# A five-stage graph and expert network, rebuilt as one block of woven streams

**Trace summary.** One profiled execution on the slowest core, in us unless ns is written; L12 is line 12 of the kernel. 1 busy time (PEld: TensorE's weight loads), 2 busy tenths in 40 slices (PEclk: granted clock), 3 DMA queues, 4 the chain that ended last, 5 costly groups with the idle time before them and its releaser, 6 DMA issues. The chain is left out here.

```text
span 1395.6 us, 31921 instructions
## 1 busy us (share of the span) xinstructions
PE 935.4 (67%) x6504; PEld 823.0 (59%) x6507; DVE 886.7 (64%) x3643; ACT 657.7 (47%) x1992; POOL 786.7 (56%) x1170
## 2 busy tenths in 40 slices
PE   4999998177999999936666778327799887000000
PEld 3999998156999999924555556215778776000000
DVE  4888886794444444426899988698455554366555
ACT  1455555195555555526788878139344443000000
POOL 2343443005655556368888882000888885787885
PEclk9999999557999999966899987555899999555555
DMA  4523221001222222224523221000333335233332
GB/s 136 160 77 80 85 80 35 4 0 41 70 68 68 68 66 66 58 60 145 154 85 86 86 83 50 23 0 0 80 98 98 97 93 77 76 83 86 88 86 71
DMA packets 142920, 103.53 MB, mean 74 GB/s; under 512 B 27664, under 2 KB 132624, under 8 KB 142736
## 3 DMA queue, kind: packets, MB, share of 16 engines
q1 hardware_dynamic: 125712, 67.74, 17.0%
q0 software_dynamic: 17152, 35.16, 10.1%
HBM read 71.90 MB, written 30.93 MB: 74 GB/s over the span
## 5 line engine op out<-in xcount | busy, mean ns | idle before, releaser
L986 ACT ACTIVATE b_e_hidT<-b_e_hidT_ps,experts_b 128x128 f32<-128x128 f32 x544 | 155.4, 369 | 108.5 <-PE b_e_hidT_ps L967 107.1
L932 POOL DMA_INDIRECT b_e_x<-xln_rows,b_e_index x136 | 132.3, 972 | 59.9 <-issue 57.7
L932 POOL DMA_INDIRECT d_e_x<-xln_rows,d_e_index x144 | 139.2, 967 | 23.8 <-POOL d_e_index L930 17.4
L1064 POOL DMA_INDIRECT cc_y<-b_y_rows,cc_index x128 | 129.3, 1010 | 35.5 <-issue 32.9
L957 PE MATMUL b_e_y_ps<-experts_W,b_e_hidT 128*128 x1088 | 146.7, 278 | 3.0 <-ACT b_e_hidT L986 1.5
L1064 POOL DMA_INDIRECT lc_y<-d_y_rows,lc_index x128 | 126.5, 988 | 36.6 <-issue 32.2
L986 ACT ACTIVATE d_e_hidT<-d_e_hidT_ps,experts_b 128x128 f32<-128x128 f32 x288 | 90.2, 364 | 118.7 <-PE d_e_hidT_ps L967 109.0
L967 PE MATMUL b_e_hidT_ps<-b_e_xT,b_e_W 128*128 128x128 f32 x1088 | 145.2, 277 | 0.0
L1004 DVE TENSOR_TENSOR b_e_y<-b_e_y_ps,experts_b 128x128 f32<-128x128 f32 x136 | 39.7, 292 | 153.8 <-PE b_e_y_ps L957 153.8
L957 PEld LDWEIGHTS b_e_y_ps<-experts_W,b_e_hidT 128*128 128x128 f32 x1088 | 132.1, 192 | 8.1 <-issue 7.1
L967 PEld LDWEIGHTS b_e_hidT_ps<-b_e_xT,b_e_W 128*128 128x128 f32 x1088 | 134.0, 194 | 0.0
(11 more groups left out here) (273 smaller groups left out, 2656.9 us busy)
## 6 DMA issues: line engine op xcount, KB each, us to landing
d_y_rows<-d_e_y SPq DMA_DIRECT2D x144, 64.0 KB
b_y_rows<-b_e_y SPq DMA_DIRECT2D x136, 64.0 KB
a_adj<-in_adj SPq DMA_DIRECT2D x32, 256.0 KB, 3.0
c_adj<-in_adj SPq DMA_DIRECT2D x32, 256.0 KB
xs<-in_x SPq DMA_DIRECT2D x32, 128.0 KB, 2.1
experts_W<-in_L_ffn_W SPq DMA_DIRECT2D x16, 256.0 KB
xln_rows<-ag_xln SPq DMA_DIRECT2D x32, 128.0 KB
experts_W<-in_L_ffn_w SPq DMA_DIRECT2D x16, 256.0 KB
```

The lines of the kernel that those rows point to most:

```text
L932: pool.indirect_dma_start(x[:, j.slot], None, xln_dram, bass.IndirectOffsetOnAxis(ap=index[:, u:u + 1], axis=0)).then_inc(x_in[j.slot], 16)
L986: op = act.activation(hidT[:, h.pair, P * k:P * k + P], hidT_ps[h.pair][:, P * k:P * k + P], ACT.Gelu if gelu else ACT.Relu, bias=c.b1[:, ...
L1064: pool.indirect_dma_start(self.y[:, g.pair, n], None, self.y_dram, bass.IndirectOffsetOnAxis(ap=self.index[:, g.pair, n:n + 1], axis=0)).t ...
```

**Old kernel.**

- median of 3 runs: 1396.67 us (1396.09 to 1398.71)
- span of the profiled execution: 1395.6 us
- TensorE matmul busy: 935.4 us, 67%
- VectorE busy: 886.7 us, 64%
- GpSimd busy: 786.7 us, 56%
- ScalarE busy: 657.7 us, 47%
- DMA: 103.53 MB, mean 74 GB/s

**Computes.**

```python
x = x + gnn_mlp(layernorm(x), adj)     # (eps*x + adj@x) @ W1 + b1, RMS norm over 512, silu, @ W2 + b2
x = x + moe_gelu(layernorm(x))         # 8 experts, hidden 512, top 2 of the gate, softmax of the two
x = x + graph_attention(layernorm(x), adj)
#   Xp = x@W_a ; A = Xp@Xp^T / (mag_i * mag_j) ; leaky(-0.2) ; masked by adj > 0 ; softmax ; elu(att@x + bias)
x = x + norm(y + moe_relu(y)) * gamma + beta     # y = layernorm(x); 16 experts, hidden 256, top 2
```

**Patch.** The kernel becomes one block without loops or barriers between stages. Each engine's program is the merge of many streams (one for each graph, chunk of tiles or stage); a table of planned times, the "clocks", sets only the order in which the pieces of the streams are laid down on an engine. Semaphores hold what must wait.

Each routed layer is cut into chunks of tiles, 20, 20, 24 for Gelu and 20, 20, 12, 12 for Relu, each routed by itself. A chunk of T tiles has 2T + E - 1 expert tiles, so 149 for Gelu and 188 for Relu. The one-hot matrices are gone: once a row's slot is known, an indirect DMA scatters it from SBUF to that slot in DRAM (buffers are zeroed first), and the experts load two tiles with a plain DMA. W1 of each tile comes by DMA straight from the weights in DRAM, at an address from a register; each engine loads its expert's offset once per tile instead of once per eight. Attention of the graphs of one Gelu chunk is woven with the Gelu and Relu expert tiles of other chunks; the Exps of two graphs stand together. Attention sends a Relu of the scores to ScalarE and folds 1/mag into Exp's scale, the broadcasts of 1/rms and 1/mag are transposes, and the first layer's norm moves from VectorE to ScalarE. Constants are made while the first graphs run; the last combination of a chunk can run before later chunks are done.

```diff
-                    col = bass.ds(a.n * G + g, 1)
-                    dve.tensor_scalar(is_row[:, a.slot, g], c.iota_row_bf[:, 0:P], row_f[:, col], None, ALU.is_equal)
-                    op = dve.tensor_scalar(is_tile[:, a.slot, g], c.iota_row_bf[:, 0:NT], tile_f[:, col], None,
-                                           ALU.is_equal)
...
-                pool.indirect_dma_start(x[:, j.slot], None, xln_dram,
-                                        bass.IndirectOffsetOnAxis(ap=index[:, u:u + 1], axis=0)
-                                        ).then_inc(x_in[j.slot], 16)
...
-                    dve.tensor_copy(W1[:, t.pair], c.W1[:, bass.ds(e * F, F)]).then_inc(W1_done, 1)
...
+def weave(*streams):
+    due = [[next(stream, None), n, stream] for n, stream in enumerate(streams)]
+    due = [entry for entry in due if entry[0] is not None]
+    while due:
+        entry = min(due, key=lambda d: (d[0], d[1]))
+        entry[0] = next(entry[2], None)
+        if entry[0] is None:
+            due.remove(entry)
...
+    def __init__(self, start, *stretches):
+        self.at = [start]
+        for count, each in stretches:
+            for _ in range(count):
+                self.at.append(self.at[-1] + each)
...
+        self.NT = 2 * T + layer.E - 1
+        self.x_dram = x_dram[0:self.NT * P, :]
+        self.y_dram = y_dram[0:self.NT * P, :]
...
+    def sync_load(self, sp, chunk, clock):
+        for q, (m, count) in enumerate(chunk.loads(), self.first_load[chunk.number]):
+            yield clock[max(0, m - 6)]
+            if m == 0:
+                sp.wait_ge(self.scattered[chunk.number], chunk.T * 2 * 16)
+            if q >= self.RING:
+                sp.wait_ge(self.x_turned, self.last_of[q - self.RING] + 1)
+            b = q % self.RING
+            sp.dma_start(self.x[:, 2 * b:2 * b + count],
+                         chunk.x_dram.rearrange("(n p) d -> p n d", p=P)[:, m:m + count]).then_inc(self.x_in[b], 16)
...
+        for m in range(-2, NT + 1):
+            yield clock[m + 2]
+            if m == -2:
+                before_first(pe)
+                pe.wait_ge(layer.experts_in[0], 16 * layer.PARTS)
+            if 0 <= m < NT:
+                self.tensor_hidden(pe, layer, base + m)
+            self.load_offset(mybir.EngineType.PE, pe, 1, chunk, m + 2)
+            if m >= 1:
+                self.tensor_project(pe, layer, base + m - 1, self.offset[mybir.EngineType.PE, base + m - 1])
+            if m + 2 < NT:
+                self.tensor_turn(pe, base + m + 2)
...
+    def sync_W1(self, sp, chunk, clock):
+        layer = chunk.layer
+        for m in range(chunk.NT):
+            n = chunk.base + m
+            w = n % self.W1_RING
+            yield clock[max(0, m - self.W1_RING + 2.5)]
+            self.load_offset(mybir.EngineType.SP, sp, 0, chunk, m)
+            row = self.offset[mybir.EngineType.SP, n]
+            if n >= self.W1_RING:
+                sp.wait_ge(self.hid_summed, n - self.W1_RING + 1)
+            sp.dma_start(self.W1[:, w, 0:layer.F], layer.W1[bass.ds(row, P), :]).then_inc(self.W1_in[w], 16)
...
+class Scatter:
+    def __init__(self, kept, route, scattered, zeroed):
+        self.kept, self.route, self.scattered, self.zeroed = kept, route, scattered, zeroed
+    def pool(self, pool, chunk, clock, buffer):
+        for i in range(2 * chunk.T):
+            yield clock[i]
+            if i == 0:
+                pool.wait_ge(self.route.slot_done, chunk.number + 1)
+                pool.wait_ge(*self.zeroed[buffer])
+            t, k = chunk.first + i // 2, i % 2
+            pool.indirect_dma_start(chunk.x_dram, bass.IndirectOffsetOnAxis(ap=chunk.layer.slot[:, t, k:k + 1], axis=0),
+                                    self.kept[:, t], None).then_inc(self.scattered[chunk.number], 16)
...
+                rows = self.kept[:, 2 * n + t] if k == 0 else self.y[:, n % self.RING, t]
+                pool.indirect_dma_start(rows, None, chunk.y_dram, bass.IndirectOffsetOnAxis(
+                    ap=self.layer.slot[:, 2 * n + t, k:k + 1], axis=0)).then_inc(self.y_in[n % self.RING], 16)
...
+    def exp_due(self, clock, n, rounds=0):
+        s, after = n - self.first, 0.0
+        if self.paired:
+            s, after = s // 2 * 2 + 1, 0.01 * (s % 2) + 0.03 * rounds
+        return clock[s + 2 * rounds + self.lag["exp"] + after]
...
+        act.activation(self.score[:, n % 2], self.A_ps[:], ACT.Relu).then_inc(self.positive_done, 1)
...
+            op = act.activation(self.e[:, n % 2, 256 * k:256 * k + 256],
+                                self.score[:, n % 2, 256 * k:256 * k + 256], ACT.Exp,
+                                bias=self.neg_max[:, n % 2, k:k + 1],
+                                scale=self.power(self.powers, "mag", n)[:, k:k + 1],
+                                accum_out=self.e_sum[:, n % 2, k:k + 1])
...
+            mm = pe.transpose(self.x_ps[:, 256 + P * k:256 + P * k + P],
+                              self.power(self.powers, "mag", n)[:, k:k + 1].to_broadcast([P, P]), c.ident[:])
...
+FIRST_CHUNKS = (20, 20, 24)
+SECOND_CHUNKS = (20, 20, 12, 12)
+SEGMENTS = ((0, 10, True), (10, 10, True), (20, 12, False))
+MLP = (-18.19, 8.0, 2.97)
...
+            weave(c.tensor(pe, plan.mlp), *[mlp.tensor(pe, plan.mlp, n) for n in range(B)],
+                  *[attention.tensor(pe, clock, segment, n) for clock, segment in zip(plan.attention, segments)
+                    for n in segment.graphs],
+                  *[route.tensor(pe, k, plan.route[k.number][13], bank[7], nothing) for k in first.chunks],
+                  *[route.tensor(pe, k, plan.route[k.number][13], bank[0],
+                                 lambda pe: experts.wait_bank_read(pe, 0)) for k in second.chunks],
+                  *[experts.tensor(pe, k, plan.experts[k.number], first_layer_over if k.number == 0 else nothing)
+                    for k in chunks])
...
+            weave(c.pool(pool, plan.mlp), mlp.pool_powers(pool, plan.mlp),
+                  *[mlp.pool(pool, plan.mlp, n) for n in range(B)],
+                  *[attention.pool_powers(pool, clock, segment) for clock, segment in zip(plan.attention, segments)],
+                  *[combine.pool_powers(pool, k, plan.combine[k.number]) for k in first.chunks],
+                  *[last.pool_powers(pool, k, plan.last[k.number]) for k in second.chunks],
+                  *[scatter.pool(pool, k, plan.scatter[k.number], k.index) for k in chunks],
+                  *[combine.pool_gather(pool, k, plan.gather[k.number]) for k in first.chunks],
+                  *[last.pool_gather(pool, k, plan.last[k.number]) for k in second.chunks])
...
```

More of the change, by code:

```diff
@@ L16, with token_rows @@
 RMS_EPS = 1e-6
-MASKED = -9000000000000000.0
+MASKED = -(2.0 ** 100)
 BIG = 3.0e38
[L21 to L54, removed]
+def token_rows(dram, n, k):
     v = dram.rearrange("(n k p) d -> n p k d", p=P, k=k)
@@ L67, in constants @@
+class Constants:
     H = 512
     HC = H // P
[L69 to L79, removed]
@@ L94, in constants @@
[L94 to L118, removed]
@@ L120, in constants @@
[L120 to L177, removed]
-            for m in range(2):
[L179 to L184, removed]
@@ new lines, in __init__ @@
+    def __init__(self, sem, keep, w, kept):
+        self.w, self.zeros = w, kept[:, 56:64]
+        self.ident = keep("ident", [P, P])
+        self.ones = keep("ones", [P, 1])
+        self.neg_half = keep("neg_half", [P, 6])
+        self.iota_row = keep("iota_row", [P, 128])
+        self.iota_i = keep("iota_i", [P, 128], I32)
+        self.before = keep("before", [P, P], BF16)
+        self.ones_bf = keep("ones_bf", [P, P], BF16)
+        self.eps_in = sem("s_eps_in")
+        self.W1_in = sem("s_W1_in")
+        self.rest_in = sem("s_rest_in")
+        self.filled = sem("s_filled")
+        self.made = sem("s_made")
+        self.zeros_done = sem("s_zeros_done")
+        self.turned = sem("s_turned")
+        self.W1T_done = sem("s_W1T_done")
+        self.gram_summed = sem("s_gram_summed")
+        self.dve_done = sem("s_dve_done")
+        self.EPS, self.GRAM, self.WEIGHTS, self.CROSS, self.B1SQ = 1, 2, 3, 5, 6
@@ new lines, with allocate @@
+    REST = 7
+    def allocate(self, own):
+        H, HC = self.H, self.HC
+        self.a_W1w = own("a_W1w", [P, H])
+        self.a_W2 = own("a_W2", [P, HC, D])
+        self.a_b1w = own("a_b1w", [P, HC])
+        self.a_gram = own("a_gram", [P, P])
+        self.a_cross = own("a_cross", [P, 1])
+        self.a_b1sq = own("a_b1sq", [P, 1])
+        self.a_eps_ident = own("a_eps_ident", [P, 512])
+        self.a_b2 = own("a_b2", [P, 2, D])
+        self.b1_col = own("s_b1_col", [P, HC])
+        self.w_col = own("s_w_col", [P, HC])
+        self.eps_bc = own("s_eps_bc", [P, 1])
+        self.sums = own("s_sums", [P, 2])
@@ new lines, in pool @@
+    def pool(self, pool, clock):
+        yield clock[-2]
+        pool.memset(self.ident[:], 0.0)
+        pool.memset(self.neg_half[:], -0.5)
```

(216 more changed lines are left out.)

2610 lines of the change are left out of this document (1300 added, 1310 removed).

**Estimate beforehand.** TensorE was taken as the bound: 916 us of work, about 15 us at the start and 40 us at the end give 971 us; about 215 us of idle time gives 1185 us, range 1080 to 1300.

**Outcome.** The kernel now needs 19.9% less time.

The changed kernel takes 1119.15 us (median of 4 runs, 1118.07 to 1120.24), 0.801 of the time before (95% interval 0.799 to 0.803).

What follows compares the result with a forecast made beforehand.

Steps and rivals of the forecast that it cites:

- TensorE is the bound, and its work adds up to 916 us: Whole kernel: TensorE busy 223 us in the first layer, 277 Gelu tiles, 184 attention, 232 Relu tiles, together 916 us.
- no other engine comes near: Whole kernel: VectorE had 887 us and loses work; GpSimd keeps about 512 row DMAs of 0.99 us.
- 15 us at the start and 40 us at the end: About 15 us until TensorE has work; about 40 us for the last 6 graphs behind the last Relu tile.
- 215 us of waits within the woven part: Estimated TensorE idle time over the whole kernel, from fixed piece order, chunk chains, table changes and narrow end: about 215 us.
- The way to a slower kernel: the granted clock falls: Woven streams' waits hold the clock at 0.5 to 0.6, doubling attention and Relu tile work: 1420 us; chance of slower 0.06.
- The changes of ScalarE's function table: ScalarE changes tables between Gelu and Exp, one listed reason for the about 215 us idle; no size of its own.

**Why the prediction was right, and what it mis-sized.**

The main cause of the measured 277 us is that routing, the last stage and most of attention now run while TensorE works on something else: its idle time fell from 460 to 192 us. Undoing the overlap alone, with the same work in another order, cost 206 us when the routings were set apart and the Relu tiles taken away from beside attention, 107 us when the last stage stood behind the last tile, 133 us when attention stood behind the Gelu tiles (with the order used for it), and 407 us for all of these, which made the kernel slower than the one before: 1526 us against 1397.

TensorE's busy time hardly moved, 935 us before and 927 us after, and that is a balance. Summed by line over the two traces, with an instant in which matmuls of several parts overlap shared among them, routing's one-hot products are gone (71 us), attention with its gate takes 150 us instead of 190, and the 337 expert tiles take 551 us where the 280 before took 446.

The prediction, 1185 us in a range from 1080 to 1300, rested on these steps:

- **TensorE is the bound, and its work adds up to 916 us.** Measured: 927 us. The sum took each stage's busy time from a window of the trace and scaled the tiles by 149/136 and 188/144. That it is right to 11 us is partly luck, as two of its parts are wrong in opposite directions. It has 509 us for the tiles and they take about 551; 20 of these are missing because the Gelu tiles before began at 330 us, in the window counted as routing (first row below), and the rest is not explained by the number of tiles. It has 184 us for attention, taken over as it stood at a granted clock of 0.80, and attention takes about 150: its score product fell from 520 to 425 ns a matmul with the same shape (rows 2 and 3, before and after), and the product that spreads 1/mag over the rows, now 64 transposes of half the width, from 28.2 to 13.6 us (rows 4 and 5). It was right that no other engine comes near: VectorE and ScalarE have 684 and 683 us, GpSimd 649 us.
- **15 us at the start and 40 us at the end.** Measured: 10 us of idle time in the first 20 us, and 52 us behind the last tile. The end was taken as 6 graphs at 6.4 us. The chain there is mostly GpSimd's row gathers one after the other (GpSimd is busy for 27.74 us), and 16 us pass behind the last of them.
- **215 us of waits within the woven part.** This is the term that was mis-sized: it measured 192 - 10 - 52 = 130 us, 85 us less. The 11 us of busy time and the 7 us at the two ends that the sum had too little took part of that back, and 66 us of error were left. The one measured number behind the 215 us was attention alone, where TensorE stood idle for 96 of 280 us before; how it was carried over to the whole kernel was not worked out. Where tiles fill attention's gaps, TensorE is busy for 75 to 93 of 100 us.
- **The way to a slower kernel: the granted clock falls.** It did not happen. While attention ran, the clock of the woven kernel was 0.88 to 0.96 in stretches of 100 us, where the attention stage before had 0.80. When attention was taken away from the Gelu tiles the clock there fell to 0.53 to 0.67, that is, to the 1.2 GHz level for much of the time, and the same 6619 matmuls took 987 us instead of 927. The rise of the mean over the span, from 0.815 to 0.932, says less: for the most part it is idle stretches at 0.50 that are gone, and there the clock cost nothing.

```profile
330.00:350.00 20.00, 18.88 (x151) 18.60 (x152) 6.95 (x25) 11.46 (x37) 17.48 (x30) 0.90 0.25 71
...
L1244 PE MATMUL c_A_ps<-c_xpT 128*128 128x256 f32 x128 | 48.8, 520 | 0.5 <-ACT c_xpT L1295 0.5
...
L1397 PE MATMUL bank<-c_xpT 128*128 128x256 f32 x128 | 38.3, 425 | 12.8 <-DVE c_xpT L1497 12.2 <-DVE r_hit L825 0.6
...
L1236 PE MATMUL c_mag_ps<-c_mag_diag,ones 128*128 128x256 f32 x64 | 28.2, 531 | 48.9 <-ACT c_mag_diag L1283 48.9
...
L1404 PE MATMUL bank<-ident,c_powers 128*128 128x128 f32 x64 | 13.6, 297 | 4.6 <-POOL c_powers L1365 4.6
```

These two rows, from the kernel whose attention stood behind the Gelu tiles in an even order (1287 us), show the clock on one instruction: start, duration, and the four matmuls of the score product of one graph, and of the next. The granted clock over them is 0.89 and 0.50.

```profile
661.19 1.24 PE L1397 MATMUL bank<-c_xpT 128*128 128x256 f32 x4
...
670.93 2.05 PE L1397 MATMUL bank<-c_xpT 128*128 128x256 f32 x4
```

The Trainium skill, page "TensorE: Matmul & The Clock Gate", section "What's actually happening", has a gate before the array that passes half or all of a 2.4 GHz clock, by how busy TensorE has been. By that rule, work woven into a thin stage pays twice, in filled gaps and in clock; the traces agree: of the 133 us that it cost to take attention away from the Gelu tiles, 60 us are TensorE's busy time for the same matmuls, and the rest is idle time.

The changes of ScalarE's function table, named among the waits, stayed cheap. Rows of the changed kernel, the loads in front of the Gelu activations and of the Exps:

```profile
L1058 ACT ACT_TABLE_LOAD x12 | 15.4, 1283 | 7.8 <-PE bank L994 7.6
...
L1465 ACT ACT_TABLE_LOAD x9 | 11.5, 1283 | 0.2
```

The changed kernel has 30 loads of 1.283 us in all, 38 us on an engine that is busy for 683 of 1119 us; with attention behind the Gelu tiles there are 10 loads, and that kernel is still slower. No run removes the loads alone. The Trainium skill, page "ScalarE: Activation LUTs", section "What ACT_TABLE_LOAD costs", gives 1283 ns for the load, which the rows show to the digit, and about 1380 ns of drain on top; by that figure the 30 would be some 80 us, an estimate that no row here isolates.

What the new form costs is also seen. In the order of the old stages the new kernel is 130 us slower than the old one. Its Relu tiles run from 1057 to 1346 us, where the old ones took 983 to 1185 us: there are 188 instead of 144, since each chunk must hold its own worst case. Its Gelu tiles, 149 instead of 136, take 305 to 630 us instead of 330 to 599. Its attention, from the first to the last score product, takes 640 to 955 us instead of 619 to 850, at a granted clock of 0.65 instead of 0.80 over most of it. How this 130 us divides between more tiles, scatters in front of them and the new attention was read from the traces only and not tried part by part. For W1 from DRAM TensorE waited 6.5 us in all in the woven kernel; what its traffic costs other transfers was not tried.

**What to carry to other kernels.**

Add up the busy time of the engine that bounds most stages, and look at the stretches in which it does nothing: that idle time, not the work of the other engines, is what a woven kernel can win, and here it won 268 of 460 us. A stage in which TensorE is two thirds busy is a good one to fill with dense tiles of a neighbouring one, because the granted clock comes back along with the gaps: without the Gelu tiles beside attention TensorE was busy for 60 us more. Check such a sum part by part, as here two wrong parts nearly cancelled. An order made for weaving need not be a good order for anything else: judge the price of undoing a part as an upper bound, since another order might do better.

**What was not expected of the hardware.**

With attention behind the Gelu tiles, TensorE was busy for 35.96 of the 50 us from 600 us on, and the granted clock there was 0.53; the busy share alone would have made this stretch look well filled. In the even order of the same, the four score matmuls of a graph took 2.05 us at 0.50 and 1.24 us at 0.89. And the DMA engines moved 224 to 251 GB/s in 9 of the changed kernel's 40 slices, W1 tiles of 256 and 128 KB among row scatters and gathers, while TensorE waited 6.5 us in all for W1.
